# The order of work on four engines of a two-layer attention kernel, rewritten in places

## The chip, the cores and the metric

One Trainium2 chip, all 8 of its cores. Each core runs the same program on its own eighth of the batch, and none waits for another. The metric is the device time of one execution in microseconds, that of the slowest core; a time given for a kernel is the median of several executions.

## What is computed

The reference takes `x` (64 x 128 x 128) and a context (64 x 77 x 128) through two layers, all in fp32. Cut to what matters:

```python
# layer 0, per batch element
h, kv = rmsnorm(x, w1), rmsnorm(ctx, w1)
q = rope(h @ Wq)                 # 16 heads of 64
k, v = rope(kv @ Wk), kv @ Wv    # 4 heads, each shared by 4 of q's
p = softmax(q @ k.T / 8 + mask)
x = x + (p @ v) @ Wo
y = rmsnorm(x, w2)
x = x + (silu(y @ Wgate) * (y @ Wup)) @ Wdown
# layer 1
q, k, v, r = x @ Wq1, ctx @ Wk1, ctx @ Wv1, pos @ Wr1     # 16 heads of 64
ac = (q + content_bias) @ k.T
bd = rel_shift((q + position_bias) @ r.T)
ef = where(segment, *((q + segment_bias) @ segment_encoding))
p = softmax((ac + bd + ef) / 8 - 1e30 * mask)
z = layernorm((p @ v) @ Wo1 + x)
out = layernorm(relu(z @ W1 + b1) @ W2 + b2 + z)
```

## The kernel before

**Tiling.** A core has 8 of the 64 batch elements. A piece of work is a small helper function that issues, for one batch element (its first argument), one step: `project(f, k)` computes half the queries of element f, `scores0(f, k)` the scores of 8 heads, `mask`, `row_max`, `exps`, `sums` and `weigh` the softmax on a tile P of 128 x 16 x 77, `transpose_probs(m, n, s)` turns four heads for the product with the values, `evict_...` copies a result out of PSUM. Helpers that both layers use take `a` (layer 0) or `e` (layer 1) as their last argument. Products of the projections are made of a high and a low part of each factor, in three matmuls (lines 85 to 87). For the shifted position term of layer 1, `positions(n, banks)` makes raw products, two engines copy them into a tile `ev`, SyncE (SP) stores them in DRAM (`bd_scratch`) and loads them back skewed (`BD`); POOL adds a mask and DVE adds them to the segment term (`add_positions`, line 1708), then to the content scores (`add_scores`, line 1714).

**Stages.** Elements overlap: while one is in its softmax, the next is projected and the one before is in its MLP. Layer 1 begins for the first elements before layer 0 ends for the last.

**What sets the order.** There are no loops over elements in the middle of the program. Each engine (PE, ACT, DVE, POOL, SP) has one list of calls written out by hand, some hundred pieces long, whose order a planner made from durations read off earlier traces. An engine runs its list strictly in order. Between engines there are only counting semaphores: a helper first waits until a counter has reached a constant and, when it is done, adds to another. A piece that stands early in a list and has to wait holds up all behind it. PE's list also has `keep_busy(n)` (line 307 issues its matmuls), two matmuls on a tile of ones whose result nobody reads; they stand where PE would idle.

**Names in what follows.** `constants()` writes the ones (line 1543), `clear_pads()` two pads (1539). `weight_high_q(k)`, `split_high`, `context_high` and `weight_high_v()` (1049) make high parts on ACT; `weight_low_...` (1629) the low parts on DVE. `evict_probs` is line 1053, `evict_keys` 1112, `evict_positions` 1144 on ACT and 1702 on DVE, `evict_normed1` 1162, `evict_values` 1174, `exps` 1093. On PE `transpose_probs` is 389, `transpose_normed1` 495, `project_keys` 323, `weigh_values0` 396, `positions` 453, `project_kv` 85 to 87. On DVE `statistics` is 1739, `mlp_residual` 1730, `weigh` 1570, `sums` 1563 and 1565, `scaled_queries` 1650, `normed` 1759. On POOL the rope product is 2111 and the segment term 2165. Some helpers whole:

```python
def keep_busy(n):
    if n == 0:
        pe.wait_ge(a["consts"], 1)
    for _ in range(2):
        nc.tensor.matmul(ps[:, 7, 0:128], ones[:, :], ones[:, :], start=True, stop=True)
...
def add_positions(f):
    dve.wait_ge(e["t_seg"], f + 1)
    dve.wait_ge(e["bd_masked"], f + 1)
    nc.vector.tensor_tensor(T[:, :, :], T[:, :, :], BD[f % 2][:, :, 0:C], ALU.add).then_inc(e["t_ready"], 1)
```

Of the kernel before, what the change touches and what calls it, by code (L numbers as in the profile page):

```python
# [107 lines left out]
def build(nc, d, out):  # L108
    with ExitStack() as ctx:
# [191 lines left out]
        def _(pe):  # L301
# [6 lines that stand above are left out]
# [38 lines left out]
            def project(f, k):  # L346
                pe.wait_ge(a["x_split"], f + 1)
                if f == 0:
                    pe.wait_ge(a["w_split"], 1 + k)
                product_of_parts(nc, ps[:, k, :], [x[:, :] for x in XS[f % 2]], [w[:, k * 512:(k + 1) * 512] for w in wqs]) \  # L350
                    .then_inc(a["q_ready"], 1)
# [160 lines left out]
            keep_busy(24)  # L512
            keep_busy(12)
            keep_busy(2)
            keep_busy(14)
            keep_busy(9)
            keep_busy(1)
            keep_busy(15)
            keep_busy(3)
            keep_busy(6)  # L520
            keep_busy(0)
            keep_busy(13)
            keep_busy(5)
            project(0, 0)
            keep_busy(18)
            keep_busy(8)
            keep_busy(4)
            project_kv(0)
            keep_busy(21)
            project_relative(0)  # L530
            project(0, 1)
            keep_busy(16)
            keep_busy(11)
            transpose_q(0, 0)
            keep_busy(7)
# [133 lines left out]
            scores0(4, 1)  # L669
            project_kv(5)  # L670
            pe.wait_ge(a["s_masked"], 9)
            project(5, 0)
            project(5, 1)
            up0(2)
# [100 lines left out]
            down0(4)  # L775
            up0(5)
            pe.wait_ge(e["bd_out_dve"], 8)
            segments_out(0)
            pe.wait_ge(a["x1t_out"], 5)
            gate(5)  # L780
# [76 lines left out]
            pe.wait_ge(e["bd_out_act"], 12)  # L857
            positions(12, (4, 3))
            transpose_probs(1, 3, e)
            transpose_normed1(0)  # L860
            pe.wait_ge(e["pt_out"], 7)
# [15 lines left out]
            positions(15, (4, 3))  # L877
            transpose_probs(2, 0, e)
            transpose_probs(2, 1, e)
            project_keys(2, 0, 5)  # L880
            pe.wait_ge(e["bd_out_dve"], 16)
# [79 lines left out]
            transpose_probs(5, 0, e)  # L961
            pe.wait_ge(e["v_out"], 11)
            values(5, 1)
# [64 lines left out]
        def _(act):  # L1028
# [155 lines left out]
            first_loads()  # L1184
            weight_high_q(0)
            split_high(0)
            weight_high_q(1)
            weight_high_kv()
# [20 lines left out]
            weights_out()  # L1209
            relative_positions(2)  # L1210
            evict_keys(0, 0, 4)
            evict_probs(0, 1, a)
            evict_probs(0, 2, a)
            evict_probs(0, 3, a)
            evict_keys(0, 1, 5)
            evict_k(1)
            split_high(2)
# [20 lines left out]
            evict_probs(1, 2, a)  # L1238
            evict_probs(1, 3, a)
            evict_keys(1, 0, 4)  # L1240
            evict_attn(1, 0, a)
            evict_qt(2, 0)
# [16 lines left out]
            evict_probs(2, 0, a)  # L1259
            split_high(5)  # L1260
            tanh(0)
            evict_probs(2, 1, a)
            evict_kv(3)
            evict_probs(2, 2, a)
            evict_probs(2, 3, a)
# [48 lines left out]
            evict_qt(5, 0)  # L1314
            evict_qt(5, 1)
            normed(3)
            exps(5, 0, a)
            evict_q(6, 0)
# [26 lines left out]
            exps(6, 3, a)  # L1345
            tanh(4)
            evict_probs(6, 0, a)
            evict_probs(6, 1, a)
            weight_high_v()
            evict_probs(6, 2, a)  # L1350
# [86 lines left out]
            evict_probs(2, 1, e)  # L1437
            relu(0)
            evict_keys(2, 0, 5)
            gather_queries(3, 1)  # L1440
            gather_queries(4, 0)
# [9 lines left out]
            evict_keys(2, 3, 3)  # L1451
            gather_queries(4, 1)
            evict_values(3, 1)
            evict_normed1(1)
            exps(3, 2, e)
            exps(3, 3, e)
            relu(1)
            evict_values(4, 0)
            evict_probs(3, 0, e)
# [10 lines left out]
            exps(4, 3, e)  # L1470
            relu(2)
            evict_keys(3, 0, 5)
            evict_probs(4, 0, e)
            gather_queries(5, 0)
# [10 lines left out]
            evict_attn(4, 1, e)  # L1485
            evict_keys(3, 3, 3)
            evict_normed1(3)
            evict_values(5, 0)
            relu(3)
# [32 lines left out]
            relu(5)  # L1522
            evict_probs(7, 0, e)
            evict_values(7, 1)
            evict_probs(7, 1, e)
            evict_probs(7, 2, e)
# [9 lines left out]
        def _(dve):  # L1536
# [5 lines left out]
            def constants():  # L1542
                nc.vector.memset(ones[:, :], 1.0).then_inc(a["consts"], 1)
# [209 lines left out]
            def normed(k, b):  # L1753
                to, done = ((Z1, e["z1_ready"]), (OUT[b % 2], e["out_ready"]))[k]
                if k == 1:
# [4 lines left out]
                                               ALU.mult, ALU.add).then_inc(done, 1)  # L1760

            clear_pads()
            constants()
            weight_low_q(0)
# [6 lines left out]
            small_terms()  # L1771
            rope_first(1)
            mask(0, 0)
            row_max(0, 0, a)
            mean_squares(1)
            scaled_gate_and_up()
            mask(0, 1)
# [16 lines left out]
            sums(1, 0, a)  # L1794
            weigh(1, 0, a)
            sums(1, 1, a)
            weigh(1, 1, a)
# [3 lines left out]
            mean_mlp(0)  # L1801
            scaled_queries()
            mean_squares(4)
# [24 lines left out]
            gate_times(1)  # L1828
            up_times(1)
            rope(4)  # L1830
            segment_table()
            residual0(2)
            bias_columns()
            negative_mask()
            evict_q1(0, 0, 4)
            mean_mlp(2)
            evict_q1(0, 1, 5)
            mask(4, 0)
            row_max(4, 0, a)
# [113 lines left out]
            normed(0, 0)  # L1953
            add_scores(2, 0)
            row_max(2, 0, e)
            evict_positions(12, 3)
            evict_positions(13, 3)
# [94 lines left out]
            weigh(6, 1, e)  # L2052
            attn_residual(5)
            statistics(0, 5)
            mlp_residual(4)
            add_positions(7)
            add_scores(7, 0)
# [43 lines left out]
        def _(pool):  # L2101
# [84 lines left out]
            split_low(1)  # L2186
            bias_columns()
            rstd_x(1)
            rope_keys(1)
            rope_cos(1)  # L2190
            split_low(2)
            context_low(1)
            rstd_x(2)
# [5 lines left out]
            rstd_x(4)  # L2199
            rope_cos(3)  # L2200
            rope_keys(3)
            split_low(4)
# [60 lines left out]
            rstd1(1, 4)  # L2263
            rstd1(0, 6)
            residual_bias(6)
            rstd1(1, 5)
            rstd1(0, 7)
# [63 lines left out]
```

## Time and profile before

| | us |
|---|---|
| median of 3 runs (lowest, highest) | 297.94 (297.65, 298.05) |
| the profiled execution's own time | 297.46 |
| its span on core 1, the slowest shown | 295.6 |
| spans of the eight cores | 295.0 to 295.6 |

The profile is one execution on the core with the longest span. The span runs from the first to the last instruction; 297.46 is that execution's time as the runs are timed. The granted clock of PE was 0.994 to 0.998 of full speed on every core, so all cores had the upper level of 2.4 GHz nearly throughout. In a line of the timeline the first number is the start and the second the length of an instruction, or of a group of like ones (x48); in brackets stands how long the engine had been idle and what released it. Neighbours on one engine overlap by some hundredths.

### The profile page before, as it was taken

How to read it: one execution, taken by the hardware profiler on the slowest of the kernel's cores; microseconds unless marked ns; L12 is line 12 of the kernel's file. 1: busy time of each engine (PE TensorE's matmuls, PEld its weight loads, DVE VectorE, ACT ScalarE, POOL GpSimd, SP SyncE). 2: the span in 40 equal slices, each digit the busy share in tenths (PEclk: the TensorE clock that was granted, in tenths of full speed). 3: DMA queues.
4: the chain of work that ended last, by engine and by line, in shares of the span. 5: the costliest groups of instructions: out<-in, count | busy, mean ns of one | idle time of the engine just before them, and what ended most of it. 6: DMA issues, size and time to landing. Idle time of an engine off the chain costs nothing.

```text
span 295.6 us, 6711 instructions; the slowest of 8 cores (295.0 to 295.6 us)
## 1 busy us (share of the span) xinstructions
PE 275.0 (93%) x2536; PEld 233.9 (79%) x2536; DVE 220.8 (75%) x435; ACT 208.0 (70%) x582; POOL 116.5 (39%) x115
## 2 busy tenths in 40 slices
PE   8899999899999989999889999999999899899972
PEld 8789676678788667878887987878988798788871
DVE  1897769687777969788763788686769888787934
ACT  2578888878759567775674167867788697798931
POOL 0437335272543465533003481430327563344131
PEclk9999999999999999999999999999999999999999
DMA  6999100103007400000996321266770303000000
GB/s 133 281 303 302 43 0 2 37 1 68 10 2 237 88 19 2 12 1 12 240 239 182 96 80 33 86 146 145 197 227 10 126 18 111 4 18 2 0 11 27
DMA packets 15079, 26.26 MB, mean 89 GB/s; under 512 B 5523, under 2 KB 10952, under 8 KB 14920
## 3 DMA queue, kind: packets, MB, share of 16 engines
q1 hardware_dynamic: 14528, 25.60, 31.4%
q8 instruction: 20, 0.33, 0.5%
q10 hardware_dynamic: 520, 0.24, 0.3%
q14 instruction: 11, 0.09, 0.1%
HBM read 16.54 MB, written 9.29 MB: 87 GB/s over the span
## 4 chain that ended last, share of the span: by engine, by line
PE 65%; ACT 13%; DMA 7%; DVE 7%; issue 4%; SPq 2%; POOL 1%; POOLq 0%; DVEq 0%; ACTq 0%
PE ps L389 8%; ACT P L1093 6%; PE ps L404 6%; PE ps L489 5%; PE ps L382 5%; PE ps L396 5%; PE ps L474 5%; PE ps L453 3%; PE ps L85 3%; PE ps L323 3%; DMA bd_scratch<-ev 3%; PE ps L442 2%; DMA rope_k<-in_rope_dram 2%; PE ps L87 2%; DMA BD<-bd_scratch 2%
## 5 line engine op out<-in xcount | busy, mean ns | idle before, releaser
L1093 ACT ACTIVATE P<-P,MX 128x77 f32<-128x77 f32 x256 | 68.2, 350 | 5.8 <-DVE MX L1558 5.4
L1053 ACT COPY PT<-ps 77x512 f32<-77x512 f32 x64 | 35.8, 585 | 16.0 <-PE ps L389 15.8
L389 PE MATMUL ps<-ident,P 128*77 128x128 f32 x256 | 35.9, 277 | 3.1 <-DVE P L1570 3.1
L1563 DVE TENSOR_REDUCE RS<-P 128x8 f32<-128x616 f32 x32 | 25.3, 792 | 15.1 <-ACT P L1093 14.6
L389 PEld LDWEIGHTS ps<-ident,P 128*77 128x77 f32 x256 | 28.8, 148 | 7.9 <-DVE P L1570 2.7
L404 PE MATMUL ps<-wo,AT 128*128 128x128 f32 x256 | 33.7, 277 | 0.0
L404 PEld LDWEIGHTS ps<-wo,AT 128*128 128x128 f32 x256 | 31.3, 192 | 1.7 <-issue 0.8
L1570 DVE TENSOR_TENSOR P<-P,RS 128x616 f32<-128x616 f32 x32 | 29.0, 906 | 0.7
L2171 POOL TENSOR_TENSOR BD<-BD,WM 128x1232 f32<-128x1232 f32 x8 | 20.8, 2602 | 19.3 <-DMA BD<-bd_scratch 19.3
L2111 POOL TENSOR_TENSOR T<-QE,rope_q 128x1024 f32<-128x1024 f32 x7 | 17.3, 2478 | 27.3 <-ACT QE L1100 27.3
L1558 DVE TENSOR_REDUCE MX<-P 128x8 f32<-128x616 f32 x32 | 25.3, 792 | 0.9
L2165 POOL TENSOR_TENSOR T<-segf,DS 128x1232 f32<-128x1232 f32 x8 | 19.3, 2415 | 16.1 <-DVE P L1714 10.2
L1057 ACT COPY AT<-ps 128x512 f32<-128x512 f32 x32 | 18.7, 588 | 9.6 <-PE ps L489 5.9
L2175 POOL TENSOR_TENSOR rs<-ve,halfneg 128x1 f32<-128x1 f32 x16 | 9.9, 620 | 35.4 <-DVE ve L1746 32.1
L1552 DVE TENSOR_TENSOR P<-ps,MK 128x616 f32<-128x616 f32 x16 | 12.8, 798 | 8.8 <-PE ps L382 8.8
L382 PE MATMUL ps<-KT,QT 64*128 64x77 f32 x256 | 17.7, 277 | 1.2 <-ACT QT L1070 1.0
L474 PEld LDWEIGHTS ps<-KT,QC 64*128 64x128 f32 x256 | 15.5, 187 | 4.0 <-ACT PT L1053 1.5
L474 PE MATMUL ps<-KT,QC 64*128 64x77 f32 x256 | 17.9, 279 | 0.7 <-ACT PT L1053 0.7
L382 PEld LDWEIGHTS ps<-KT,QT 64*128 64x128 f32 x256 | 15.7, 187 | 3.6 <-issue 2.0
L1714 DVE TENSOR_TENSOR P<-ps,T 128x616 f32<-128x616 f32 x16 | 12.8, 799 | 6.6 <-PE ps L474 6.4
L2143 POOL TENSOR_TENSOR rs<-ms,halfneg 128x1 f32<-128x1 f32 x8 | 4.6, 576 | 32.5 <-DVE ms L1617 32.5
L396 PE MATMUL ps<-PT,VA 77*64 77x512 f32 x64 | 16.7, 613 | 0.5 <-ACT PT L1053 0.5
(158 smaller groups left out, 640.5 us busy)
## 6 DMA issues: line engine op xcount, KB each, us to landing
bd_scratch<-ev SPq DMA_DIRECT2D x32, 216.0 KB, 3.5
BD<-bd_scratch SPq DMA_DIRECT2D x8, 848.5 KB, 5.6
w_scratch<-BD SPq DMA_DIRECT2D x1, 1648.0 KB, 8.0
wo<-in_wo_dram SPq DMA_DIRECT2D x2, 512.0 KB, 7.8
WM<-w_scratch SPq DMA_DIRECT2D x1, 616.0 KB, 6.0
P<-in_wq_dram SPq DMA_DIRECT2D x2, 256.0 KB, 4.5
ev<-in_wr_dram SPq DMA_DIRECT2D x1, 512.0 KB, 6.0
XR<-in_x_dram SPq DMA_DIRECT2D x8, 64.0 KB, 2.2
```

Of the source, the lines that this page charges most:

```text
L382: mm = nc.tensor.matmul(ps[:, S_BANKS[2 * k + u], i * C:(i + 1) * C], QT0[half(u), 4 * k + i, :], KT0[half(u), k, :], start=True, stop=True)
L389: mm = nc.tensor.transpose(ps[0:C, S_BANKS[n], (slot % 4) * S:(slot % 4 + 1) * S], P[:, slot, :], ident[:, :])
L396: mm = nc.tensor.matmul(ps[half(u), k, :], VA0[m % 2][:, 2 * k + u, :], PT[:, 8 * k + 4 * u:8 * k + 4 * u + 4, :], start=True, stop=True)
L404: mm = nc.tensor.matmul(ps[:, 5 if s is a else 4, 0:H], AT[:, c, :], (wo0 if s is a else t["wo1"])[:, c, :], start=(c == 0), stop=(c == CC ...
L474: mm = nc.tensor.matmul(ps[:, S_BANKS[2 * k + u], i * C:(i + 1) * C], QC[f % 2][half(u), 4 * k + i, :], KT1[half(u), 4 * k + i, f % KB, :] ...
L1053: nc.scalar.copy(PT[:, 4 * n:4 * n + 4, :], ps[0:C, S_BANKS[n], :].rearrange("c (n q) -> c n q", n=4)).then_inc(s["pt_out"], 1)
L1093: last = nc.scalar.activation(P[:, n, :], P[:, n, :], ACT.Exp, bias=MX[:, n:n + 1])
L1558: nc.vector.tensor_reduce(MX[:, 8 * k:8 * k + 8], P[:, 8 * k:8 * k + 8, :], AX.X, ALU.max, negate=True).then_inc(s["s_max"], 1)
L1563: nc.vector.tensor_reduce(RS[:, h], P[:, h, :], AX.X, ALU.add).then_inc(s["sum_ready"], 1)
L1570: nc.vector.tensor_tensor(P[:, h, :], P[:, h, :], bcast_last(RS[:, h], C), ALU.mult).then_inc(s["p_normed"], 1)
L2165: nc.gpsimd.tensor_tensor(T[:, :, :], bcast_mid(seg[:, :], NH), bcast_last(DS[:, :], C), ALU.mult).then_inc(e["t_seg"], 1)
L2171: nc.gpsimd.tensor_tensor(BD[f % 2][:, :, 0:C], BD[f % 2][:, :, 0:C], WM[:, :, :], ALU.add).then_inc(e["bd_masked"], 1)
```

## The change

Nothing is computed differently, and no instruction is added. In the lists of PE, ACT, DVE and POOL, 16 to 31 calls stand one or more places elsewhere; the list of SP is the same. One wait on PE, ahead of `values(5, 1)`, is gone: it asked for a count of evicted values. The core of the diff (pairs of ACT neighbours that change places in the same manner are left out):

```diff
@@ line 510
 keep_busy(24)
-keep_busy(12)
-keep_busy(2)
+keep_busy(3)
 keep_busy(14)
-keep_busy(9)
-keep_busy(1)
-keep_busy(15)
-keep_busy(3)
 keep_busy(6)
 keep_busy(0)
 keep_busy(13)
 keep_busy(5)
-project(0, 0)
+keep_busy(12)
 keep_busy(18)
 keep_busy(8)
 keep_busy(4)
+keep_busy(2)
+keep_busy(9)
+keep_busy(1)
+keep_busy(15)
+project(0, 0)
 project_kv(0)
 keep_busy(21)
 project_relative(0)
 project(0, 1)
 keep_busy(16)
+transpose_q(0, 0)
 keep_busy(11)
-transpose_q(0, 0)
 keep_busy(7)
...
@@ line 667
 scores0(4, 1)
-project_kv(5)
 pe.wait_ge(a["s_masked"], 9)
 project(5, 0)
+project_kv(5)
 project(5, 1)
...
@@ line 773
 down0(4)
-up0(5)
 pe.wait_ge(e["bd_out_dve"], 8)
 segments_out(0)
+up0(5)
 pe.wait_ge(a["x1t_out"], 5)
...
@@ line 856
 positions(12, (4, 3))
+transpose_normed1(0)
 transpose_probs(1, 3, e)
-transpose_normed1(0)
 pe.wait_ge(e["pt_out"], 7)
...
@@ line 876
 transpose_probs(2, 0, e)
+project_keys(2, 0, 5)
 transpose_probs(2, 1, e)
-project_keys(2, 0, 5)
 pe.wait_ge(e["bd_out_dve"], 16)
...
@@ line 959
 transpose_probs(5, 0, e)
-pe.wait_ge(e["v_out"], 11)
 values(5, 1)
...
@@ line 1183
 weight_high_q(0)
+weight_high_q(1)
 split_high(0)
-weight_high_q(1)
 weight_high_kv()
...
@@ line 1313
 evict_qt(5, 1)
+exps(5, 0, a)
 normed(3)
-exps(5, 0, a)
 evict_q(6, 0)
...
@@ line 1344
 tanh(4)
+weight_high_v()
 evict_probs(6, 0, a)
 evict_probs(6, 1, a)
-weight_high_v()
 evict_probs(6, 2, a)
...
@@ line 1469
 relu(2)
+evict_probs(4, 0, e)
 evict_keys(3, 0, 5)
-evict_probs(4, 0, e)
 gather_queries(5, 0)
...
@@ line 1759
 
+constants()
 clear_pads()
-constants()
 weight_low_q(0)
...
@@ line 1770
 rope_first(1)
+scaled_gate_and_up()
 mask(0, 0)
 row_max(0, 0, a)
 mean_squares(1)
-scaled_gate_and_up()
 mask(0, 1)
...
@@ line 1793
 weigh(1, 0, a)
+scaled_queries()
 sums(1, 1, a)
 weigh(1, 1, a)
 rope_sin(2)
 rope(2)
 residual0(0)
 mean_mlp(0)
-scaled_queries()
 mean_squares(4)
...
@@ line 1827
 up_times(1)
+bias_columns()
 rope(4)
 segment_table()
 residual0(2)
-bias_columns()
-negative_mask()
 evict_q1(0, 0, 4)
 mean_mlp(2)
 evict_q1(0, 1, 5)
+negative_mask()
 mask(4, 0)
...
@@ line 2051
 attn_residual(5)
+add_positions(7)
 statistics(0, 5)
 mlp_residual(4)
-add_positions(7)
 add_scores(7, 0)
...
@@ line 2184
 split_low(1)
-bias_columns()
 rstd_x(1)
 rope_keys(1)
 rope_cos(1)
 split_low(2)
-context_low(1)
+bias_columns()
 rstd_x(2)
...
@@ line 2198
 rope_cos(3)
+context_low(1)
 rope_keys(3)
...
@@ line 2262
 rstd1(0, 6)
+rstd1(1, 5)
 residual_bias(6)
-rstd1(1, 5)
 rstd1(0, 7)
```

Three of the places, as the engines' queues hold them. DVE at the end of the program, about 267 to 271 us: the weighting of the probabilities of element 6 (first row), `attn_residual(5)`, then `statistics(0, 5)` (BN_STATS), `mlp_residual(4)`, `add_positions(7)` (T<-T,BD) and `add_scores(7, 0)`. Before:

```order
L1570 TENSOR_TENSOR P<-P,RS 128x616
L1735 TENSOR_TENSOR QT<-ps,QT 128x128
L1739 BN_STATS st<-QT 128x6
L1730 TENSOR_TENSOR QT<-ps,QT 128x128
L1708 TENSOR_TENSOR T<-T,BD 128x1232
L1714 TENSOR_TENSOR P<-ps,T 128x616
```

and now:

```order
L1569 TENSOR_TENSOR P<-P,RS 128x616
L1734 TENSOR_TENSOR QT<-ps,QT 128x128
L1707 TENSOR_TENSOR T<-T,BD 128x1232
L1738 BN_STATS st<-QT 128x6
L1729 TENSOR_TENSOR QT<-ps,QT 128x128
L1713 TENSOR_TENSOR P<-ps,T 128x616
```

`add_positions(7)` stands ahead of the two small pieces that stood ahead of it.

ACT at about 130 us: exponentials, the tanh of element 4, then the evictions of probabilities (PT) of element 6 and `weight_high_v()` (its tile is named wq_high<-QT1b here, after the memory that it shares). Before:

```order
L1093 ACTIVATE P<-P,MX 128x77 x4
L1087 ACTIVATE TH<-ps 128x512
L1053 COPY PT<-ps 77x512 x2
L1049 ACTIVATE wq_high<-QT1b 128x1024
L1053 COPY PT<-ps 77x512 x2
L1066 COPY KT<-ps 128x154
```

and now:

```order
L1092 ACTIVATE P<-P,MX 128x77 x4
L1086 ACTIVATE TH<-ps 128x512
L1048 ACTIVATE wq_high<-QT1b 128x1024
L1052 COPY PT<-ps 77x512 x4
L1065 COPY KT<-ps 128x154
```

`weight_high_v()` stands ahead of the first two evictions.

PE at about 200 us, one piece of the difference: positions, `transpose_probs(1, 2)` and `(1, 3)` (L389), `transpose_normed1(0)` (L495), the product with the values:

```order
 L389 MATMUL ps<-ident,P 77x128 x4
 L453 MATMUL ps<-RB,QT1b 128x108 x8
-L389 MATMUL ps<-ident,P 77x128 x4
-L495 MATMUL ps<-ident,HN 128x128
+L495 MATMUL ps<-ident,HN 128x128
+L389 MATMUL ps<-ident,P 77x128 x4
 L489 MATMUL ps<-PT,QB 64x128 x8
 L453 MATMUL ps<-RB,QT1b 128x108 x8
```

The single transposition goes ahead of the four.

## Rows read from the trace of the kernel before

**Rows 1.** Page, part 1: busy us (share of the span) and instructions of one engine.
```profile
PE 275.0 (93%) x2536; PEld 233.9 (79%) x2536; DVE 220.8 (75%) x435; ACT 208.0 (70%) x582; POOL 116.5 (39%) x115
```

**Rows 2.** Page, part 4: the chain that ended last, by engine.
```profile
PE 65%; ACT 13%; DMA 7%; DVE 7%; issue 4%; SPq 2%; POOL 1%; POOLq 0%; DVEq 0%; ACTq 0%
```

**Rows 3.** Timeline, core 1, start us, length us, engine, line, operation, out<-in, [idle before <-releaser].
```profile
0.83 0.30 DVE L1539 MEMSET XC<- 64x128 f32 x2 [0.83 <-PEq L2324]
...
1.23 0.17 DVE L1543 MEMSET ones<- 128x128 f32 x1
...
1.45 7.11 PE L307 MATMUL ps<-ones 128*128 128x128 f32 x48 [1.45 <-DVE ones L1543]
...
11.82 0.43 PE L85 MATMUL ps<-wkv_low,ctxT_part_high 128*77 128x512 f32 x1 [0.88 <-DVE wkv_low L1629]
```

**Rows 4.** Timeline, core 0, start.
```profile
11.70 0.47 PE L85 MATMUL ps<-wkv_low,ctxT_part_high 128*77 128x512 f32 x1
```

**Rows 5.** Timeline, core 1, ACT and PE about 130 us.
```profile
129.50 0.58 ACT L1053 COPY PT<-ps 77x512 f32<-77x512 f32 x1
...
130.46 0.58 ACT L1053 COPY PT<-ps 77x512 f32<-77x512 f32 x1 [0.39 <-PE ps L389]
...
130.94 1.06 ACT L1049 ACTIVATE wq_high<-QT1b 128x1024 fp32r<-128x1024 f32 x1
...
131.42 1.08 PE L396 MATMUL ps<-PT,VA 77*64 77x512 f32 x4
```

**Rows 6.** Timeline, core 1, PE at 201 us.
```profile
201.01 0.27 PE L495 MATMUL ps<-ident,HN 128*128 128x128 f32 x1
```

**Rows 7.** Chain of waits, core 1, 201 to 204 us: start us, length us, what.
```profile
201.21 0.13 ACT PT L1053
...
201.69 0.26 ACT HNT L1162
...
201.96 0.43 ACT ev L1144
...
202.43 1.15 PE ps L453 x16
```

**Rows 8.** Timeline, core 1, ACT about 239 us.
```profile
239.29 0.43 ACT L1112 COPY KT<-ps 128x308 f32<-128x308 f32 x1
...
239.59 0.60 ACT L1053 COPY PT<-ps 77x512 f32<-77x512 f32 x1
```

**Rows 9.** Chain of waits, core 1, about 240 us.
```profile
239.64 1.15 PE ps L323 x8
```

**Rows 10.** Timeline, core 1, POOL, DVE and PE about 270 us.
```profile
266.27 2.83 POOL L2165 TENSOR_TENSOR T<-segf,DS 128x1232 f32<-128x1232 f32 x1 [3.12 <-DVE DS L1721]
...
267.21 0.29 DVE L1739 BATCH_NORM_STATS2 st<-QT 128x6 f32<-128x128 f32 x1
...
267.44 0.29 DVE L1730 TENSOR_TENSOR QT<-ps,QT 128x128 f32<-128x128 f32 x1
...
269.13 1.44 DVE L1708 TENSOR_TENSOR T<-T,BD 128x1232 f32<-128x1232 f32 x1 [1.40 <-POOL T L2165]
...
273.28 0.33 PE L495 MATMUL ps<-ident,HN 128*128 128x128 f32 x1 [0.16 <-DVE HN L1759]
```

**Rows 11.** Timeline, core 1, POOL and DVE about 223 us.
```profile
223.16 2.27 POOL L2165 TENSOR_TENSOR T<-segf,DS 128x1232 f32<-128x1232 f32 x1
...
223.32 2.77 DVE L1570 TENSOR_TENSOR P<-P,RS 128x616 f32<-128x616 f32 x1
```

**Rows 12.** Timeline, core 1, DVE and POOL, 41 to 50 us.
```profile
41.19 0.80 DVE L1570 TENSOR_TENSOR P<-P,RS 128x616 f32<-128x616 f32 x1
...
42.00 2.35 POOL L2111 TENSOR_TENSOR T<-QE,rope_q 128x1024 f32<-128x1024 f32 x1 [5.32 <-ACT QE L1100]
...
43.95 0.80 DVE L1563 TENSOR_REDUCE RS<-P 128x8 f32<-128x616 f32 x1 [1.95 <-ACT P L1093]
...
49.44 0.85 DVE L1650 TENSOR_SCALAR wq<-wq 128x1024 f32<-128x1024 f32 x1
```

More of the change, by code:

```diff
@@ L1210, in _ @@
             relative_positions(2)
+            evict_probs(0, 1, a)
             evict_keys(0, 0, 4)
-            evict_probs(0, 1, a)
             evict_probs(0, 2, a)
             evict_probs(0, 3, a)
+            evict_k(1)
             evict_keys(0, 1, 5)
-            evict_k(1)
             split_high(2)
@@ L1239, in _ @@
             evict_probs(1, 3, a)
+            evict_attn(1, 0, a)
             evict_keys(1, 0, 4)
-            evict_attn(1, 0, a)
             evict_qt(2, 0)
@@ L1259, in _ @@
             evict_probs(2, 0, a)
-            split_high(5)
             tanh(0)
@@ L1263, in _ @@
             evict_kv(3)
+            split_high(5)
             evict_probs(2, 2, a)
@@ L1438, in _ @@
             relu(0)
+            gather_queries(3, 1)
             evict_keys(2, 0, 5)
-            gather_queries(3, 1)
             gather_queries(4, 0)
@@ L1451, in _ @@
             evict_keys(2, 3, 3)
-            gather_queries(4, 1)
             evict_values(3, 1)
@@ L1457, in _ @@
             relu(1)
+            gather_queries(4, 1)
             evict_values(4, 0)
@@ L1486, in _ @@
             evict_keys(3, 3, 3)
+            evict_values(5, 0)
             evict_normed1(3)
-            evict_values(5, 0)
             relu(3)
@@ L1523, in _ @@
             evict_probs(7, 0, e)
+            evict_probs(7, 1, e)
             evict_values(7, 1)
-            evict_probs(7, 1, e)
             evict_probs(7, 2, e)
@@ L1954, in _ @@
             add_scores(2, 0)
+            evict_positions(12, 3)
             row_max(2, 0, e)
-            evict_positions(12, 3)
             evict_positions(13, 3)
```

## Prediction

> **What bounds the kernel now.** Read the page's first part first: TensorE (PE) is busy for 275.0 of the span's 295.6 us, all other engines 75% or less [rows 1]. Then its fourth part: of the chain that ended last, 65% lies on PE, and no other engine has more than ACT's 13% [rows 2]. The reader should see a kernel whose PE queue is nearly without gaps. What is left to win are the short holes in that queue, and everything that lengthens a hole, or opens one, is paid in full, since no later slack on PE gives it back. So I read the timeline of the slowest core (core 1) around each moved piece and asked three things: does PE wait there now, for whom, and does the new order bring that release forward or push it back? Some 16 to 31 pieces per engine move and nothing is removed but a wait on a counter that had long been reached. The work is the same, so the sum is one of waits only.
>
> **Where a move costs something.** Four places have a consumer that stands ready.
>
> (a) Tail, VectorE (DVE). Before, DVE came to the position addition of batch 7 with nothing to do for 1.40 us, since GpSimd (POOL) made its other operand from 266.27 to 269.10; the two small pieces ahead of it, statistics(0,5) and mlp_residual(4), lay in that hole, from 267.21 to 267.44 + 0.29 = 267.73 [rows 10]. The addition still can't start before 269.13 and lasts 1.44. The two pieces now follow it, so they come out of the hole and stand between the addition and add_scores(7,0). Their price is from 267.21 to 267.73, 0.52, less the 0.04 by which neighbours on DVE overlap there (an estimate between 0 and the 0.06 by which the first of them overlaps the second: 267.21 + 0.29 against 267.44): 0.48. Behind them are the row maximum, its exponentials, and normed(0,5), for whose transposition PE waits already, 0.16 us at 273.28 [rows 10]. Nothing in between is idle, so the wait becomes 0.64, and the last batch's probabilities, which end the chain, come as much later. **+0.48**, bounds 0.29 (one of the two pieces hidden again) and 0.58 (both durations whole).
>
> (b) ScalarE (ACT) at 130 us. weight_high_v() takes 1.06 us and stood behind the two evictions of probabilities (6,0) and (6,1); it now stands ahead of both. Before: eviction at 129.50, an idle 0.39 until PE had transposed the next four heads, eviction at 130.46 to 131.04, and PE's weigh_values0(6,0), which reads both, at 131.42 [rows 5]. Now: 129.50 + 1.06 = 130.56, less an overlap of 0.10 (130.46 + 0.58 against 130.94) = 130.46 for the first, 0.48 on for the second, which ends at 130.94 + 0.58 = 131.52. That is 0.10 behind the time at which PE wants it. The slack of 0.38 and the idle 0.39 hide nearly all of the 1.06. **+0.10**, bounds 0 and 0.20 (with no overlaps).
>
> (c) PE at 201 us. transpose_normed1(0) goes ahead of transpose_probs(1,3). It is one matmul, 0.27 us by its row, and starts where it starts 0.20 ahead of PE's next (201.01 to 201.21) [rows 6, 7]. The eviction that waits for the four transposes, at 201.21, is thus later by about 0.22, and in ACT's queue behind it stand the eviction of the normed transposition (201.69) and that of positions (201.96), for which PE waits before its next positions at 202.43 [rows 7]: the chain has no hole that could take it up. **+0.22**, bounds 0 (if ACT takes the short eviction so early that the order doesn't matter) and 0.27.
>
> (d) ACT at 239 us. evict_probs(4,0) is now ahead of evict_keys(3,0): the keys' copy, at 239.29 for 0.43, begins one copy of 0.60 later less the overlap, at 239.77, and ends at 240.20 [rows 8]. The second half of PE's eight key projections, which may write that bank, begins about 239.64 + 1.15/2 = 240.21 [rows 9]. With a step of a few hundredths from release to start: **+0.06**, bounds 0 and 0.17.
>
> **The start: nothing, on the slowest core.** The ones are now written first, in the place of the pads, 0.83 instead of 1.23, so PE's filler (48 instructions, 7.11 us from 1.45) starts 0.40 earlier; fillers that stood behind project(0,0) stand ahead of it [rows 3]. On core 1 PE's first project_kv() at 11.82 had waited 0.88 for DVE's wkv_low [rows 3], which hangs on loads and on DVE's own work: earlier fillers don't move it, and fillers ahead of project(0,0) have that wait to lie in. **0** here. Bounds: −0.40 (the whole lead) and +0.30 (project(0,0) ends later by what of its new fillers isn't covered by the lead and the wait, an estimate: if the 12 filler instructions take as long as such twelve in the first group, 12 x 7.11/48 = 1.78, the lead and the wait give 1.28, and a part of the remaining 0.5 is missing). Core 0 has no wait at that place, at 11.70 [rows 4], and could keep the lead.
>
> **Moves that I cost at nothing.** scaled_queries() (0.85) goes to DVE's hole from 41.99 to 43.95 [rows 12], where it is off the busy stretch at 49.44; PE is not waiting for DVE at the latter, so this gains nothing either. scaled_gate_and_up() earlier, bias_columns() earlier, negative_mask() later, context_low(1) later: each has its reader many us behind it. The exchanges of neighbours on ACT (exponentials ahead of normed(3), gathers and keys, values and probabilities) shift one short copy against another, with readers on PE that stand behind other PE work of 0.9 us or more; if that cover were gone, each would cost one copy, 0.4 to 0.6 [rows 8]. On PE, project_kv(5), up0(5), segments_out(0) and project_keys(2,0) change places with independent matmuls. No move shortens a wait of PE that lies on the chain, so I book no gain.
>
> **Sum:** 0.48 + 0.10 + 0.22 + 0.06 = +0.86. The profiled execution took 297.46, so 298.3 against it; the median of the runs shown, 297.94, is 0.48 above that execution, so **298.8** on the median. About 0.2% (0.6 us) is what a measurement here can tell from no change; +0.86 is 0.29%.
>
> **Rivals.**
>
> B, a lock between DVE and POOL (more slower). At 223 us POOL ran a two-input operation from 223.16 for 2.27, and DVE's weighting, 0.80 us elsewhere [rows 12], took 2.77, as if it had stood still while POOL ran [rows 11]. scaled_queries() now meets POOL's rope product at 42.00. If POOL comes first, DVE ends at 42.00 + 2.35 + 0.85 = 45.20, 1.25 past the hole's end at 43.95, and batch 1's probabilities are late for PE. That gives 298.8 + 0.9 (0.35 taken up by PE's filler) to 1.25, some 299.7 to 300. Against it: DVE's previous piece ends at 41.99 [rows 12] and neighbours overlap, so DVE should be a hair ahead. It decides on 0.1 us. The Trainium skill, "SBUF — State Buffer", section "Who interferes with whom", says that the engine which issues first holds the shared pair of ports for its whole instruction while the other fully blocks; by that rule rows 11 are such a case, and the outcome here is all or nothing rather than a mixture.
>
> C, the lead at the start is kept (not slower). Mechanism: the 0.40 of the earlier filler goes through project(0,0) to project_kv() on the cores that don't wait there, and the kernel's time is the slowest core's. It decides when the slowest core is one bound by PE's own queue, as core 0 [rows 4], rather than by wkv_low. Then 298.8 − 0.4 = 298.4; with (c) and (d) also at their lower bound 298.1, and with (b) at 0 too 298.0. If moreover a hole in PE's queue that I hold for unchanged closes by 0.5, 297.5. For it: the cores' spans are within 0.6 us, so any may be the slowest.
>
> D, nothing is seen: every piece lands in slack, (a) too, because PE's 0.16 wait is followed by holes that I did not see filled, and the time stays 297.9. Against it: PE's wait there stands already [rows 10].
>
> **How the numbers follow.** My forecast 0.50, B 0.13, C 0.20 (half of it within 0.6 us of before, a quarter faster by more), D 0.17. Faster by over 0.2% (below 297.3): a part of C and the tail of D, 0.13. Slower by over 0.2% (above 298.5): B 0.13, of my forecast's half 0.40 (its sum lies only 0.27 over the limit, and measurement has its own 0.2), and a little of C, 0.02: 0.55. Within: 0.32. The bounds of the terms alone sum to 0.29 − 0.40 and 1.22 + 0.30; the range takes the first with a little for unseen closing holes, and reaches at the top to B: 297.4 to 300.1.
>
> **What would show it.** (a) right: in the changed profile the position addition at about 269 keeps an idle stretch ahead of it of about 1.9 and add_scores(7,0) starts 0.5 later behind two small pieces; PE's wait for normed(0,5) near 274 is about 0.64. (b): PE waits some 0.1 for PT at 131.5. (c): positions near 202.6 wait longer for ACT's copy. Start: core 1's project_kv() at 11.8 still waits for wkv_low. B: the scaling of the queries lasts 3 us, not 0.85. Wrong, if the gap between cores 0 and 1 changes by 0.4 with the whole kernel's time following core 0, or if the time falls under 297.3, which would mean a PE wait closing that I listed as untouched.

## The result, and the profile after

The changed kernel takes 298.79 us (median of 7 runs, 298.54 to 299.60); the kernel before, run beside it, 298.05 (7 runs). The ratio is 1.0032, 95% interval 1.0018 to 1.0046: slower, by 0.5 to 1.4 us. The prediction was 298.8. The engines' totals tell little: PE is at 93% as in [rows 1], with the same instructions. The profiled execution took 298.79, its slowest core (core 3) 297.0. The page of the changed kernel, first part:

```profile
PE 276.5 (93%) x2536; PEld 235.0 (79%) x2536; DVE 221.4 (75%) x435; ACT 207.5 (70%) x582; POOL 117.6 (40%) x115
```

The total hides where the time went, since the cores of one execution are up to 1.6 us apart at 87 us (85.93 to 87.55 in the trace before) and scatter again later. What can be compared is how long one core takes from one marker of its own trace to the next. Most of these stretches agree within 0.02 between cores (two have other values on some cores, in brackets), so a table of them resolves what the medians can't:

| stretch of a core | before | changed | difference |
|---|---|---|---|
| DVE's weighting at 41 us, to PE's transposition of layer 0's normed rows (line 410) at 87 us | 45.93 | 45.93 | 0 |
| PE's transposition of layer 0's normed rows at 87 us, to a later one at 125 us | 38.33 | 38.33 | 0 |
| from there to DVE's first copy of positions at 138 | 12.58 | 12.80 | +0.22 |
| ACT's copy of positions at 189, to the product with the values at 201 | 11.79 | 11.78 | -0.01 |
| from there to transpose_normed1 at 221 | 20.38 (21.20) | 20.49 (21.42) | +0.11 |
| to transpose_normed1 at 248 | 26.22 (26.4 to 26.6) | 26.47 (26.7 to 26.9) | +0.25 |
| to transpose_normed1(5) at 273 | 25.27 | 25.53 | +0.26 |
| to transpose_normed1(7) at 286 | 13.45 | 13.40 | -0.05 |
| sum of the differences | | | +0.78 |

(The stretch from 138 to 189 us is left out: it goes through the stores and loads of `bd_scratch`, and scatters by 1 us between the cores of either kernel: 50.6 to 51.4 before, 50.6 to 51.5 now. A small change there would not be seen.) Four steps, at the four places that the prediction named, and nothing in the other stretches of the table; but of the four sizes none is the predicted one. The values in brackets at 221 us are worth a look, as they cost more than the whole change. In the trace before, cores 0 and 3, DVE's normed(0,1) (L1759) and POOL's mask of `BD` (L2171), which starts when a load has landed:

```profile
219.50 0.35 DVE L1759 SCALAR_TENSOR_TENSOR HN<-QT,rs,rows 128x128 f32<-128x128 f32 x1
219.76 2.60 POOL L2171 TENSOR_TENSOR BD<-BD,WM 128x1232 f32<-128x1232 f32 x1 [4.74 <-DMA BD<-bd_scratch]
```

```profile
218.38 2.66 POOL L2171 TENSOR_TENSOR BD<-BD,WM 128x1232 f32<-128x1232 f32 x1 [4.25 <-DMA BD<-bd_scratch]
218.62 2.58 DVE L1759 SCALAR_TENSOR_TENSOR HN<-QT,rs,rows 128x128 f32<-128x128 f32 x1
```

On core 3 POOL is first and DVE's piece takes 2.58 instead of 0.35. That is the mechanism of rival B, at a place where nothing was moved. The three cores of the kernel before that have 21.20, and the two of the changed kernel that have 21.42, all show such a long piece of DVE (2.6 to 2.7; on core 3 of the changed kernel it is the one ahead, L1749), and so do one to four cores in every other profile taken here, and no core without the high value. Such a core loses 0.8 us up to 221 and, together with some of the others, up to 0.4 up to 248. Core 3 of the changed kernel, the slowest, is one of them.

Now the four places. In the tail, in the timeline of core 1 (compare [rows 10]):

```profile
266.53 2.83 POOL L2164 TENSOR_TENSOR T<-segf,DS 128x1232 f32<-128x1232 f32 x1 [3.12 <-DVE DS L1720]
...
269.39 1.44 DVE L1707 TENSOR_TENSOR T<-T,BD 128x1232 f32<-128x1232 f32 x1 [1.96 <-POOL T L2164]
270.75 0.29 DVE L1738 BATCH_NORM_STATS2 st<-QT 128x6 f32<-128x128 f32 x1
270.96 0.27 DVE L1729 TENSOR_TENSOR QT<-ps,QT 128x128 f32<-128x128 f32 x1
271.15 0.79 DVE L1713 TENSOR_TENSOR P<-ps,T 128x616 f32<-128x616 f32 x1
...
273.81 0.33 PE L495 MATMUL ps<-ident,HN 128*128 128x128 f32 x1 [0.44 <-DVE HN L1758]
```

DVE's hole before the addition is 1.96 where it was 1.40, the two small pieces stand behind it, and PE's wait at the transposition is 0.44 where it was 0.16: +0.28, not +0.48. About 130 us (compare [rows 5]; this core runs 0.69 earlier than it did in the profile before):

```profile
128.81 1.05 ACT L1048 ACTIVATE wq_high<-QT1b 128x1024 fp32r<-128x1024 f32 x1
129.76 1.05 ACT L1052 COPY PT<-ps 77x512 f32<-77x512 f32 x2
130.96 1.08 PE L396 MATMUL ps<-PT,VA 77*64 77x512 f32 x4
```

ACT's second copy ends at 129.76 + 1.05 = 130.81 and PE begins 0.15 later: it now waits. About 201 us (compare [rows 6, 7]), PE's single transposition ahead of the four:

```profile
199.30 0.33 PE L495 MATMUL ps<-ident,HN 128*128 128x128 f32 x1
...
199.46 0.60 PE L389 MATMUL ps<-ident,P 128*77 128x128 f32 x4
...
200.10 0.58 ACT L1052 COPY PT<-ps 77x512 f32<-77x512 f32 x1 [1.19 <-PE ps L389]
200.58 0.26 ACT L1161 COPY HNT<-ps 128x128 f32<-128x128 f32 x1
200.74 0.52 ACT L1143 COPY ev<-ps 128x432 f32<-128x432 f32 x1
...
201.32 1.15 PE L453 MATMUL ps<-RB,QT1b 64*128 64x108 f32 x16 [0.23 <-ACT ev L1143]
```

PE's wait for ACT's copy is 0.23; in the trace before it was 0.12 on core 0 (202.24, where the row ahead of it, 201.03 and 1.09 long, ends at 202.12). And about 240 us (compare [rows 8, 9]):

```profile
239.30 0.59 ACT L1052 COPY PT<-ps 77x512 f32<-77x512 f32 x1
239.48 1.56 PE L323 MATMUL ps<-ctxT,wk 128*128 128x154 f32 x8
239.77 0.43 ACT L1111 COPY KT<-ps 128x308 f32<-128x308 f32 x1
```

Here the reader should see the 1.56: the same eight matmuls took 1.31 before, on this core too. A wait inside a merged row doesn't show in brackets; the row is just longer. Instruction by instruction, the fifth matmul, which overwrites the bank of keys that ACT copies, starts 0.06 after that copy ends (on core 0, 239.92 after 239.86).

At 42 us, where rival B had its place (compare [rows 12]):

```profile
40.50 0.80 DVE L1569 TENSOR_TENSOR P<-P,RS 128x616 f32<-128x616 f32 x1
41.22 0.68 DVE L1649 TENSOR_SCALAR wq<-wq 128x1024 f32<-128x1024 f32 x1
41.31 2.81 POOL L2110 TENSOR_TENSOR T<-QE,rope_q 128x1024 f32<-128x1024 f32 x1 [5.80 <-ACT QE L1099]
```

DVE is first by 0.09, and it is POOL's product that takes 2.81 instead of 2.35; on all eight cores it is so, and the stretch from 41 to 87 us is as long as before. The Trainium skill, "SBUF — State Buffer", section "Who interferes with whom", has it that the first to issue keeps the shared pair and the other is blocked; this trace agrees, the late one being longer by 0.46 of the 0.59 us for which DVE's piece still ran (41.22 + 0.68 less 41.31).

### The profile page after: what moved, and what is told of

Its sections match the earlier page's. It is cut to its first block, busy times and chain, and to the rows that moved or that the text cites. A ratio compares the mean times of both kernels' runs of the same rounds, so it can differ in the third digit from the quotient of the medians.

```text
span 297.0 us, 6711 instructions; the slowest of 8 cores (295.8 to 297.0 us)
## 1 busy us (share of the span) xinstructions
PE 276.5 (93%) x2536; PEld 235.0 (79%) x2536; DVE 221.4 (75%) x435; ACT 207.5 (70%) x582; POOL 117.6 (40%) x115
## 4 chain that ended last, share of the span: by engine, by line
PE 71%; ACT 14%; DVE 9%; issue 4%; POOL 0%; POOLq 0%; DVEq 0%; ACTq 0%
PE ps L389 8%; ACT P L1092 7%; PE ps L404 6%; PE ps L396 5%; PE ps L382 5%; PE ps L307 5%; PE ps L453 5%; PE ps L442 4%; PE ps L474 4%; PE ps L489 4%; PE ps L323 3%; PE ps L373 2%; PE ps L85 2%; PE ps L508 2%; PE ps L432 2%
## 5 line engine op out<-in xcount | busy, mean ns | idle before, releaser
L389 PE MATMUL ps<-ident,P 128*77 128x128 f32 x256 | 36.0, 276 | 3.2 <-DVE P L1569 3.0
L389 PEld LDWEIGHTS ps<-ident,P 128*77 128x77 f32 x256 | 29.0, 148 | 7.9 <-DVE P L1569 2.9
L307 PE MATMUL ps<-ones 128*128 128x128 f32 x104 | 16.4, 316 | 1.1 <-DVE ones L1542 1.1
```

Source lines behind the costliest of these rows:

```text
L389: mm = nc.tensor.transpose(ps[0:C, S_BANKS[n], (slot % 4) * S:(slot % 4 + 1) * S], P[:, slot, :], ident[:, :])
```

## The experiments

Besides the median of the slowest core, each kernel below has the span of the core in the middle of the eight, averaged over its runs with its standard error; the scatter of single cores falls on it less. Before, that was 295.47 ± 0.06, 295.28 ± 0.04 and 295.32 ± 0.04 in the three groups of runs; for the changed kernel it was 296.27 ± 0.09. Most of the intervals of the ratios below are ± 0.2 to 0.3%, and +0.78 us is 0.26%, so a ratio alone hardly tells it from nothing; the core in the middle and the stretches can.

**The four moves alone.** `e1_four_in` is the kernel before with these edits only:

```diff
-statistics(0, 5)          # DVE
-mlp_residual(4)
 add_positions(7)
+statistics(0, 5)
+mlp_residual(4)
...
+weight_high_v()           # ACT
 evict_probs(6, 0, a)
 evict_probs(6, 1, a)
-weight_high_v()
...
+transpose_normed1(0)      # PE
 transpose_probs(1, 3, e)
-transpose_normed1(0)
...
+evict_probs(4, 0, e)      # ACT
 evict_keys(3, 0, 5)
-evict_probs(4, 0, e)
```

> The kernel before with only the four moves that the prediction priced: add_positions(7) ahead of two small pieces on DVE, weight_high_v() ahead of two evictions and evict_probs(4,0) ahead of evict_keys(3,0) on ACT, transpose_normed1(0) ahead of transpose_probs(1,3) on PE. Theory S (the four make the loss): the two profiles so far show +0.22 at 131 us, +0.09 at 202, +0.26 at 240 and +0.20 from 249 to 286; the same four steps appear here, together +0.78, ratio 1.0026, about 298.8 where before is 298.0. Theory P (the prediction's own sizes): +0.10, +0.22, +0.06, +0.48. Theory T (the loss is made at the start, by filler moved ahead of project(0,0)): 298.0 to 298.3, ratio below 1.001.

Ratio 1.0052 (1.0020 to 1.0084), median 299.05 against 298.35; core in the middle 296.20 ± 0.09, +0.73. Its stretches: 12.81, 11.78, 20.48, 26.46 to 26.86, 25.54, 13.40, those of the changed kernel. So Theory S holds: the four moves make the loss. (The ratio came out above the 1.0026 expected, with that inside its interval.)

**The changed kernel without them.** `e2_four_out`.

> The changed kernel with those four moves undone and all others kept. Theory S: 0.78 under the changed kernel, within 0.2 us of before (ratio 0.9993 to 1.0007); the four steps are gone from the stages and none else moves. Theory T: still slower than before by 0.4 to 0.8, ratio 1.0013 to 1.0027.

Ratio 1.0002 (0.9977 to 1.0027); core in the middle 295.52 ± 0.07, +0.05. Stretches, where most cores agree: 12.59, 11.79, 20.38, 26.22, 25.27, 13.45: before's. The four moves are the loss, and all the others together, the removed wait among them, cost nothing that shows.

**The start undone, the rest kept.** `e3_start_out`.

> The changed kernel with the start undone: PE's filler and transpose_q(0,0), DVE's ones and scaled_gate_and_up(), ACT's weight_high_q(1) where they stood before. Theory S: as slow as the changed kernel, +0.78, ratio 1.0026; the DVE addition at about 13 us lasts 0.69 on all cores again (1.1 on five of eight in the changed kernel), and from project_kv to the weighting at 41 us all cores take 29.4 (five took 29.9 to 30.2), but the slowest core gains nothing by it, since the cores that lose 0.7 there are those that began early. Theory T: 0.4 to 0.8 faster than the changed kernel, within 0.3 us of before.

Ratio 1.0026 (0.9999 to 1.0053), core in the middle 296.09 ± 0.06, +0.62: not told from the changed kernel's 296.27 ± 0.09. The addition at 13 us is at 0.69 again and seven cores take 29.4 to 29.5 (one took 31.6, for a reason that stays open). So Theory T, that the loss is made at the start, falls.

**Only the start's filler.** In two versions, with the ones ahead of the pads (`e4_fill_in`) and without (`e7_fill_only`).

```diff
-project(0, 0)
 keep_busy(18)
 keep_busy(8)
 keep_busy(4)
+project(0, 0)
```

> The kernel before with only the start's filler order and the ones ahead of the pads. If the filler ahead of project(0,0) holds it up: project(0,0) not before 10.5 on any core on which PE's queue binds (before: 8.4 to 9.7), the DVE addition at 13.4 or later meets POOL's product and lasts 1.1, and 29.9 to 30.2 from project_kv to the weighting. Theory S: the cores come to 87 us within 87.0 to 87.5 (before: 85.9 to 87.6), the slowest core no later than before: ratio 0.999 to 1.001. Theory T: slower by 0.4 to 0.8, ratio 1.0013 to 1.0027.

> The kernel before with only the filler order of the start, the ones left where they were. If the filler ahead of project(0,0) is PE's limit there: project(0,0) not before 10.9 to 11.0 on any core (0.4 later than with the ones first), the DVE addition near 14 meets POOL's product and lasts 1.1 on most cores, project_kv to the weighting 30.2 to 30.6 on them, median core +0.6. If the filler is covered: project(0,0) at 8.4 to 9.7 as before, +0.

Ratios 1.0028 (1.0005 to 1.0051) and 1.0001 (0.9982 to 1.0020); core in the middle +0.32 and +0.45 (± 0.1). The first is slower than Theory S gave: its median is about 1 us above that of the kernel before, and its interval leaves out 1. Against the filler as the cause stand e7, with the same filler 0.4 later, and e9 below, with all of e4's edits, neither of which shows it. In e4's profiled execution the slowest core, 299.1, lost it from 138 to 189 us, where it took 53.7 and the others 50.8 to 51.5; whether that holds for the other executions is not shown. project(0,0) came at 9.6 to 10.7 in e4 and at 9.6 to 11.1 in e7, so "not before 10.5" and "not before 10.9" both missed: some cores are through their filler sooner (last section). The DVE addition lasted 1.1 on three cores of e4 and four of e7, not on most. The rest of the mechanism is as expected. In the changed kernel, core 7, start:

```profile
7.79 3.07 PE L307 MATMUL ps<-ones 128*128 128x128 f32 x26
...
10.62 0.48 PE L85 MATMUL ps<-wq_low,XS_high 128*128 128x512 f32 x1
...
13.06 0.68 DVE L1587 TENSOR_TENSOR T<-QE,rope_q 128x512 f32<-128x512 f32 x1
13.27 1.06 POOL L2121 TENSOR_TENSOR KA<-KS,rope_k 77x256 f32<-77x256 f32 x1 [2.59 <-ACT VA L1105]
13.78 1.11 DVE L1589 TENSOR_TENSOR T<-T,QB 128x512 f32<-128x512 f32 x1
```

Filler holds project(0,0) to 10.62, while the keys' projection behind it isn't later; so POOL's work on the keys falls on DVE's on the queries. Both take longer than on cores that are apart (0.73 and 0.69), which is the mechanism of rival B at a place where I had not looked: POOL's product starts while DVE's piece from 13.06 still runs, to 13.74, and DVE's next starts while POOL's runs. By the rule of the Trainium skill cited above, two-input operations of DVE and POOL's reads exclude each other; the 0.33 that POOL loses and the 0.42 that DVE loses agree. From project_kv() to the weighting at 41 us such cores take 29.9 to 30.2 instead of 29.4. But these are the cores that came early, and they end up beside the late ones.

**Two other moves of the start, and all of it.** `e8_wgu_wq` has scaled_gate_and_up() and weight_high_q(1) moved, `e9_start_in` all five moves of the start.

> The kernel before with only scaled_gate_and_up() ahead of mask(0,0) and weight_high_q(1) ahead of split_high(0). If, as predicted, both are covered: mask(0,0) 0.25 to 0.35 later after project_kv but the weighting at 41 us at +29.4 of project_kv as before, median core within 0.15. If DVE's early start matters: weighting at +29.7, median core +0.3; and a wait for the MLP weights' load shows ahead of the scaling on cores that began early.

> The kernel before with all five moves of the start together: filler, transpose_q(0,0), ones first, weight_high_q(1), scaled_gate_and_up(). Filler order alone cost a core in the middle of the eight 0.3 to 0.45 us, yet the changed kernel without its four priced moves cost only 0.05. If the parts of the start add up: median core +0.4 here. If another move of the start gives the filler's cost back (ACT makes the second high part sooner, so DVE is through earlier): +0.05. In the first case something after 87 us gives it back instead, and the stages after it would have to be shorter in the changed kernel.

e8: ratio 1.0003 (0.9983 to 1.0024), core in the middle +0.06; the weighting is at 29.4 to 29.6 behind project_kv(). Covered, as predicted. e9: ratio 0.9997 (0.9979 to 1.0014), core in the middle 295.56 ± 0.09, +0.24, between the two values that I had set against each other: with errors of 0.1 this doesn't decide whether the parts of the start add up. For the slowest core, the metric, nothing that can be told from zero shows in e2, e7 or e9; the one exception is e4.

**Halves.** `e6_halves`: on DVE only mlp_residual(4) goes behind the addition; weight_high_v() goes one place earlier only.

```diff
 statistics(0, 5)
-mlp_residual(4)
 add_positions(7)
+mlp_residual(4)
...
 evict_probs(6, 0, a)
+weight_high_v()
 evict_probs(6, 1, a)
-weight_high_v()
```

> The kernel before with halves of two of the four moves, and the ones written first. On DVE only mlp_residual(4) behind add_positions(7), statistics(0,5) stays ahead: if the first small piece fills a gap that stands there anyway and each further one costs its step of 0.20, the four-move kernel's +0.28 of add_scores(7,0) becomes +0.08; if each of the two costs half, +0.14; by the prediction's sizes +0.24. On ACT weight_high_v() only one place earlier, ahead of evict_probs(6,1): if what counts is that it is ahead of the eviction that PE waits for, +0.22 at 131 as with the whole move; if the idle 0.39 takes it up, +0.1 or less. Ones first: filler starts at 1.06, project_kv no earlier on cores where it waits for wkv_low or the context's low part, and the span of the median core unchanged within 0.15.

The stretch to 273 is 25.35, +0.08, exactly the one step less the gap. The stretch to 138 is 12.81, +0.22 as with the whole move: only the order against evict_probs(6,1) matters. In both, ACT works through the 0.39 for which it had idled, and the second copy ends at the same time. Ratio 1.0007 (0.9980 to 1.0034), core in the middle 295.58 ± 0.10, +0.31. With the ones first, the filler starts at 1.06, but project_kv() comes at 10.7 to 12.0 where it came at 10.6 to 12.2. In its timeline, core 0:

```profile
268.79 1.44 DVE L1708 TENSOR_TENSOR T<-T,BD 128x1232 f32<-128x1232 f32 x1 [1.63 <-POOL T L2165]
270.15 0.28 DVE L1730 TENSOR_TENSOR QT<-ps,QT 128x128 f32<-128x128 f32 x1
270.35 0.79 DVE L1714 TENSOR_TENSOR P<-ps,T 128x616 f32<-128x616 f32 x1
```

The addition ends at 270.23. The next piece, if it doesn't read the sum, starts 0.08 ahead of that end, and the one that does read it 0.20 after this. Alone it would start 0.04 after the end. So one piece costs 0.12 - 0.04 = 0.08, and two cost 0.28.

**Exchanges of my own, for a gain.** If the rows that tell of a loss are read rightly, they should also name a gain. PE waited 0.83 for the copy of element 2's normed rows at 235.6, which stood behind a copy of values that ACT itself had waited 0.32 for. Before, core 0:

```profile
234.78 0.58 ACT L1174 COPY QE<-ps 77x512 f32<-77x512 f32 x1 [0.32 <-PE ps L87]
235.58 0.39 PE L467 MATMUL ps<-DW,x1T 128*128 128x16 f32 x2 [0.83 <-ACT HNT L1162]
```

The edits:

```diff
+evict_positions(12, 4)    # ACT; PE waits for zt_out before rows_out(2)
 evict_probs(1, 3, e)
 evict_normed1(0)
-evict_positions(12, 4)
...
+evict_normed1(2)          # ACT; PE waits for v_out before project_keys(3, 0)
 evict_values(4, 1)
-evict_normed1(2)
...
-statistics(1, 4)          # DVE, in e5 only
 centre(0, 5)
 normed(0, 5)
+statistics(1, 4)
```

> The kernel before with three exchanges of my own, each at a place where PE waits in its trace, to see if the reading of rows also finds a gain: on ACT evict_positions(12) ahead of evict_probs(1,3) and evict_normed1(0) (ACT idles 1.08 just before), on ACT evict_normed1(2) ahead of evict_values(4,1) (PE waits 0.83 for it at 235.6), on DVE statistics(1,4) behind normed(0,5) (PE waits 0.16 at 273). Two waits are added on PE that keep the banks apart. If a PE wait that ends with the moved piece is paid in full: about -0.2 at 202, -0.7 at 235, -0.1 at 273, together -1.0, ratio 0.9966. If later waits give it back, as in a kernel whose slack lies elsewhere: the stage that follows each place grows by as much, ratio 0.999 to 1.001.

> The kernel before with two of my three exchanges: evict_positions(12) ahead of evict_probs(1,3), and evict_normed1(2) ahead of evict_values(4,1). The third one (statistics(1,4) behind normed(0,5)) shortened one stage by 0.19 and lengthened the next by as much. If it was worth nothing: the stage to 273 back at 25.27, the one to 286 at 13.45, and the median core -0.55 under before as with three, ratio 0.998. If it was worth something: -0.35.

e5: 297.62 against 297.96, ratio 0.9975 (0.9952 to 0.9998), core in the middle 294.75 ± 0.10, -0.53. e10, without the third: 297.48 against 298.02, ratio 0.9974 (0.9958 to 0.9990), core in the middle 294.80 ± 0.09, -0.52. Both are faster than the kernel before, by 0.25%, but by half of the 1.0 expected of the three. Stretches of e10: to 221 us 20.15 (-0.23), to 248 25.88 (-0.34), then 25.27 and 13.45, unchanged. The third exchange brought -0.19 and +0.19: worth nothing, as PE's wait there was not what the last batch's probabilities hung on. The first gave what was expected, the second -0.34 of the -0.7. Its timeline, e10, core 5:

```profile
234.06 0.24 ACT L1164 COPY HNT<-ps 128x128 f32<-128x128 f32 x1
...
234.36 0.40 PE L467 MATMUL ps<-DW,x1T 128*128 128x16 f32 x2
...
235.27 2.11 ACT L1095 ACTIVATE P<-P,MX 128x77 f32<-128x77 f32 x8 [0.21 <-DVE MX L1560]
...
237.28 1.11 ACT L1171 ACTIVATE HT<-ps,b 128x128 f32<-128x128 f32 x4
...
238.44 1.31 PE L323 MATMUL ps<-ctxT,wk 128*128 128x154 f32 x8 [0.28 <-ACT HT L1171]
```

PE's wait of 0.83 is gone, but PE now comes too early for ACT's relu, which stands behind eight exponentials that wait for DVE's row maximum, and waits 0.28 there, where it had not waited.

## Why the prediction was right, and where it was not

- **Sum, sign and places**: predicted +0.86 in four places; the stretches show +0.78 in the same four, undoing them takes it away (e2), and alone they bring it (e1). The median moved by 0.74. That the time came out at 298.8 nearly to the digit is luck in part: the errors of the four sizes are -0.27, +0.12, -0.12 and +0.19 and cancel.
- **(a), +0.48 predicted, +0.21 measured** (+0.26 and -0.05), below its lower bound of 0.29. Failed step: "less the 0.04 by which neighbours on DVE overlap". Before, add_scores followed an addition whose result it reads, with a gap of 0.04; independent small pieces start 0.08 ahead of an end and follow each other by 0.20. Two steps of 0.20 less 0.12 are 0.28. Of this some 0.05 is given back in the last stretch: add_scores(7,1) starts 0.37 behind normed(0,5) in the trace before (273.24 and 272.87) and 0.27 behind it now (273.67 and 273.40).
- **(b), +0.10 predicted, +0.22 measured**, above its upper bound of 0.20. Failed step: "131.52. That is 0.10 behind the time at which PE wants it". The copy's end was right (130.81, and 131.50 with the 0.69 by which this core runs earlier), but it isn't the start of its reader; PE began 0.15 after it, and 0.14 after it in e1 and e6.
- **(c), +0.22 predicted, +0.10 measured** (+0.11 and -0.01), within its bounds. Failed step: "starts where it starts 0.20 ahead of PE's next". The next there was a product of another shape; ahead of the four transpositions, the single one lengthens the queue by less, and ACT's copy comes 0.11 later.
- **(d), +0.06 predicted, +0.25 measured**, above its bound of 0.17. Failed step: "begins about 239.64 + 1.15/2 = 240.21". The row was of the chain of waits, which begins where the chain passes onto the group, not where the group starts. The timeline has the group from 0.16 earlier, and so its fifth matmul at 240.10, before the copy's new end at 240.20. Waiting costs 0.15, and the first matmul after the wait takes up 0.10 more than one in a running row.
- **The start, 0 on the slowest core**: right for the metric as far as e9 tells (298.01 against 298.02). The sign named for it did not come: core 1's project_kv() was to wait at 11.8 and came at 10.62 after a wait of 0.13, while cores 0, 4 and 6 waited 0.76 to 1.37; which cores wait changes from execution to execution. Not foreseen: the early cores lose up to 0.8 by a collision of DVE and POOL at 13 us. Rival C's lead of 0.40 is there at the filler (1.06 for 1.45) but is not kept: on core 0, which was to show it, project_kv() waited 1.37, and the difference between the spans of cores 0 and 1 is 0.3 as before.
- **Rival B** was right about the mechanism and wrong about the side: at 42 us DVE was first by 0.09, as argued. The mechanism does cost time, 0.8 us and more on some cores at 219 us, but in both kernels alike.
- **Moves costed at nothing**: right for all of them together. e2 has them and is at 1.0002, and at +0.05 ± 0.09 for the core in the middle; that each by itself is worth nothing is not shown, since the filler alone cost that core 0.3 to 0.45.

## What to carry to other kernels

Where one queue is nearly full, look at every moved piece for the one consumer that stands ready, and price the order only against the piece that it waits for; the rest of the moves together were free here. Take the start of an instruction from the timeline, never from a chain or a merged row, and add the way from an end to its reader: two of the four sizes were missed by that, and the other two by a step between neighbours that was read where other pieces stand. A wait on the fullest engine that ends with a copy queued behind another copy which itself waited was a gain to be had by an exchange, until the next release took over, here after 0.34 of the 0.83. And look for values of one stretch that some cores show and others don't: the largest loss found here, up to 1.2 us on such a core, was a collision that both kernels had.

## What the runs showed of the hardware that I had not expected

- A matmul that had to wait holds up the next by more than one in a row: at 240 us the fifth of eight was followed after 0.23 instead of 0.13, so that a wait of 0.15 cost 0.25. (The first of the eight, which had not waited, took 0.23 in both kernels.)
- The filler at the start runs at two paces, though the granted clock of the profile stands at 1.00 throughout. In the changed kernel, core 0 and core 3, windows of 1 us at 3 and at 6 us (columns: us, PE busy and matmuls, PE clock, DMA share, GB/s):

```profile
3.00:4.00 1.00, 1.00 (x7) 1.00 0.84 204
6.00:7.00 1.00, 1.00 (x12) 1.00 0.79 202
```

```profile
3.00:4.00 1.00, 1.00 (x7) 1.00 1.07 293
6.00:7.00 1.00, 1.00 (x7) 1.00 0.88 209
```

  The count in brackets has every matmul that touches the window, also those that overlap; by their starts, the pace of core 0 goes from one in 0.21 us to one in 0.11 at about 4 us, that of core 3 at about 6.9. That is why project(0,0), behind the same 60 filler instructions, started anywhere from 9.2 to 10.6 us. What decides when a core changes pace, these runs don't show.
- The cores' distance at 87 us, up to 1.6 us in the trace before, is not what is left at the end, where their spans are within 0.6. The stretch from 138 to 189 us (50.6 to 51.4) and the collision at 219 us (0.8, and up to 0.4 behind it) reorder them. So the slowest core's time scatters by some 0.7 us (standard deviation) from run to run, while most stretches within a core repeat to 0.02.
- A DVE piece and a POOL piece that exclude each other cost the later one a little less than the time for which the earlier one still runs: 0.46 of 0.59 at 42 us, 2.23 of 2.42 at 219 us on core 3 before (218.38 + 2.66 less 218.62). Which is first can hang on the landing of a load, and then differs between cores that run the same program.
